# Gating the later quad placements, the gate transposes, the logit sum matrix and the score-bank waits in a two-layer attention and expert kernel

## What was changed

It has four parts.

1. In each attention stage's first batch, SyncE waits, before it places quad 1, until all twelve DMAs of quad 0 have landed; so does GpSimd in the first attention stage (in the second it places no quad but 0).
2. In each expert stage's first batch the gates are transposed behind the fifth hidden tile and not behind the sixth (k == ST + 1; ST is 3), on TensorE and in the ScalarE copy that follows.
3. PAIR, the 32x16 matrix of ones and zeros that sums the high and low logits, is made once at the kernel's start and not at the start of each expert stage.
4. The score units go head by head: TensorE waits for the maxima of one bank before it writes that bank, then for those of the other; VectorE reads in the same order.

```diff
         def first_stats_dve(dve):
+            dve.wait_ge(ident_in, 16)
+            dve.tensor_tensor(PAIR[:], IDENT[0:2 * NR, 0:NR], IDENT[0:2 * NR, NR:2 * NR], ALU.add).then_inc(ms["zero"], 1)
             dve.wait_ge(ins, 16 * BATCHES)
...
-                PAIR = mb("PAIR", [2 * NR, NR])
...
-                            if k == ST + 2 and b == 0:
+                            if k == ST + 1 and b == 0:
                                 gates_in(s)
...
-                    dve.wait_ge(ms["zero"], 4 * occ + 3)
-                    dve.tensor_tensor(PAIR[:], IDENT[0:2 * NR, 0:NR], IDENT[0:2 * NR, NR:2 * NR], ALU.add).then_inc(ms["zero"], 1)
+                    dve.wait_ge(ms["zero"], 1 + 3 * occ + 3)
...
                 def router_sum(pe, r):
                     pe.wait_ge(ms["logits_in"], r + 1)
-                    pe.wait_ge(ms["zero"], 4 * occ + 4)
+                    pe.wait_ge(ms["zero"], 1)
...
-                            if k == ST + 2 and b == 0:
+                            if k == ST + 1 and b == 0:
                                 gates_transposed(s)
...
+                def placed_first(eng):
+                    for part in "qk":
+                        eng.wait_ge(A[f"placed_{part}0"], 16 * 6)
...
+                            if (a, r) == (0, 1):
+                                placed_first(sp)
                             sp.wait_ge(A["lo"], nth(a, 2 * (r // 2)) + 1)
                             place_q(sp, r, 0)
...
                         if x[0] == "PLACE" and (first_layer or x[2] == 0):
                             a, r = x[1:]
                             n = 2 * (r // 2) + 1
+                            if (a, r) == (0, 1):
+                                placed_first(pool)
...
-                            for pr, qt, c0 in parts:
-                                n = (qt + 1) * P
-                                for h in range(2):
+                            for h in range(2):
+                                for pr, qt, c0 in parts:
+                                    n = (qt + 1) * P
                                     z, src = 4 * y + 2 * pr + h, PS[:, b0 + h, c0:c0 + n]
                                     dve.tensor_tensor_reduce(out=src, in0=src, in1=MKB[:, SEQ - n:], scale=-1.0,
...
-                            if i >= 2:
-                                pe.wait_ge(A["smax"], maxima(i - 2))
...
-                            for pr, qt, c0 in parts:
-                                n = (qt + 1) * P
-                                for h in range(2):
+                            for h in range(2):
+
+                                if i >= 2:
+                                    pe.wait_ge(A["smax"], maxima(i - 2) - (READS[(i - 2) % NU] // 2 if h == 0 else 0))
+                                for pr, qt, c0 in parts:
+                                    n = (qt + 1) * P
                                     z = 4 * y + 2 * pr + h
                                     mm = pe.matmul(PS[:, b0 + h, c0:c0 + n], QZ[0:MAXROW, z, qt * P:(qt + 1) * P],
```

More of the change, by code:

```diff
@@ L140, in kernel_program @@
         IDENT = sb(top, "IDENT", [P, P])
+        PAIR = sb(top, "PAIR", [2 * NR, NR])
         ln_stats = sem("ln_stats")
```

## What the kernel has to compute

```python
x = x + 0.5 * _L0_ffn_ref(_layernorm(x), ...)     # gated FFN, width 688, weights looked up in a 16-entry table
x = x + _L0_attn_ref(_layernorm(x), ...)          # 16 heads of 16, causal, ALiBi bias
x = x + 0.5 * _L0_ffn_ref(_layernorm(x), ...)
x = x + 0.5 * _L1_ffn_ref(_layernorm(x), ...)     # experts
x = x + _L1_attn_ref(_layernorm(x), ...)          # 16 query heads, 4 key heads, rotary, causal
x = x + 0.5 * _L1_ffn_ref(_layernorm(x), ...)     # experts
# experts: 2 shared and 16 routed, each of width 176, all computed for every token
scores = sigmoid(flat @ centroids.T) + bias
vals, idx = top_k(scores, 4)                      # gating: vals at idx, 0 elsewhere, divided by their sum
out = flat + shared(flat) + sum_e gating[e] * (relu(flat @ w1[e] + b1[e]) @ w2[e] + b2[e])
```

## The kernel as it stood

| what | value |
|---|---|
| time, median of 3 (lowest, highest) | 1361.3 us (1360.93, 1363.84) |
| the profiled execution: its time, its span | 1361.17 us, 1359.3 us |
| busy in the span: PE, DVE, ACT, POOL | 94%, 61%, 45%, 37% |
| chain that ended last: PE, DVE, issue, ACT, POOL, DMA | 81%, 6%, 5%, 3%, 2%, 1% |
| mean granted TensorE clock | 0.979 of full speed |

### Its profile

One profiled execution on the slowest core, in us unless ns is written; L12 is line 12 of the kernel. 1 busy time (PEld: TensorE's weight loads), 2 busy tenths in 40 slices (PEclk: granted clock), 3 DMA queues, 4 the chain that ended last, 5 costly groups with the idle time before them and its releaser, 6 DMA issues.

```text
span 1359.3 us, 20721 instructions
## 1 busy us (share of the span) xinstructions
PE 1278.4 (94%) x7216; PEld 974.4 (72%) x7216; DVE 830.9 (61%) x2243; ACT 616.8 (45%) x1119; POOL 497.6 (37%) x480
## 2 busy tenths in 40 slices
PE   6999889999999989999999979999998899999997
PEld 4688656666678868787888866666665778878785
DVE  8856598888647753444544369887873754443422
ACT  3543245546534544443544414444545554444442
POOL 0243523333122424454444453233301444354443
PEclk9999989999999999999999989999999899999999
DMA  7300444333131012332222223111103322222232
GB/s 191 61 1 1 61 59 66 53 66 58 21 133 66 1 54 85 111 99 79 73 82 72 87 60 98 37 36 33 40 14 133 109 81 69 85 66 78 72 99 93
DMA packets 57304, 94.57 MB, mean 70 GB/s; under 512 B 13329, under 2 KB 18321, under 8 KB 57009
## 3 DMA queue, kind: packets, MB, share of 16 engines
q1 hardware_dynamic: 51504, 83.64, 22.1%
q0 software_dynamic: 5120, 9.12, 4.2%
q10 hardware_dynamic: 576, 0.50, 0.2%
HBM read 70.54 MB, written 2.36 MB: 54 GB/s over the span
## 4 chain that ended last, share of the span: by engine, by line
PE 81%; DVE 6%; issue 5%; ACT 3%; POOL 2%; DMA 1%; ACTq 0%; SPq 0%; POOLq 0%; DVEq 0%
PE PS L236 16%; PE PS L227 12%; PE PS L228 11%; PE PS L229 11%; PE PS L237 8%; PE PS L1786 5%; PE PS L1758 5%; PE PS L1736 5%; ACT PT L1551 2%; PE PS L479 2%; DVE PS L1622 2%; POOL HLM L1026 2%; PE PS L201 1%; DVE MASKS L450 1%; PE PS L1770 1%
## 5 line engine op out<-in xcount | busy, mean ns | idle before, releaser
L1026 POOL TENSOR_TENSOR HLM<-HFM,HHM 128x512 fp32r<-128x512 f32 x176 | 233.4, 1329 | 274.9 <-ACT HHM L987 152.6
L1104 DVE TENSOR_TENSOR HFM<-HR,GB 128x512 f32<-128x512 f32 x176 | 146.3, 837 | 301.7 <-POOL HLM L1026 274.8
L236 PE MATMUL PS<-W,HHM 128*128 128x512 f32 (+1 forms) x800 | 296.8, 405 | 10.7 <-POOL HLM L1026 10.0
L1551 ACT ACTIVATE PT<-PS 128x512 f32<-128x512 f32 (+1 forms) x352 | 177.4, 557 | 173.9 <-PE PS L1770 137.1
L1622 DVE CUSTOM_DVE_ANT_0 PS<-PS,MKB 128x128 f32<-128x128 f32 (+3 forms) x512 | 234.1, 522 | 26.1 <-PE PS L1736 26.0
L974 ACT ACTIVATE HR<-PS,B 128x512 f32<-128x512 f32 (+1 forms) x200 | 137.4, 687 | 228.1 <-PE PS L229 225.6
L237 PE MATMUL PS<-W,HLM 128*128 128x256 f32 (+1 forms) x800 | 225.0, 281 | 0.0
L236 PEld LDWEIGHTS PS<-W,HHM 128*128 128x128 f32 (+1 forms) x800 | 151.4, 189 | 57.5 <-POOL HLM L1026 20.3
L227 PE MATMUL PS<-XH,W 128*128 128x512 f32 (+1 forms) x400 | 159.3, 398 | 1.1 <-DVE W L616 0.9
L228 PE MATMUL PS<-XH,W 128*128 128x512 f32 (+1 forms) x400 | 159.1, 398 | 0.0
L229 PE MATMUL PS<-XL,W 128*128 128x512 f32 (+1 forms) x400 | 158.9, 397 | 0.0
(11 more groups left out here) (157 smaller groups left out, 2123.9 us busy)
## 6 DMA issues: line engine op xcount, KB each, us to landing
GB<-gates SPq DMA_DIRECT2D x64, 256.0 KB, 3.2
RAW<-in_m_w SPq DMA_DIRECT2D x50, 256.0 KB, 5.9
QZ<-QKH SPq DMA_DIRECT2D x124, 64.0 KB, 2.8
GB<-gates SPq DMA_DIRECT2D x32, 224.0 KB, 2.8
GB<-gates SPq DMA_DIRECT2D x32, 192.0 KB, 2.8
KS<-QKH POOLq DMA_DIRECT2D x80, 64.0 KB, 3.8
GB<-gates SPq DMA_DIRECT2D x32, 160.0 KB, 2.5
GB<-gates SPq DMA_DIRECT2D x32, 128.0 KB, 2.9
```

Of the source, the lines that this page charges most:

```text
L236: pe.matmul(PS[:, 4 + j, :].rearrange("p (a n) -> p a n", a=2), h_hi[:, tok], w, start=first, stop=False)
L1026: pool.tensor_tensor(HL[0:w, k % 2, :], h_tile(k), HH[0:w, k % 3, :].bitcast(F32), ALU.subtract).then_inc(ms["hl"], 1)
L1104: dve.tensor_tensor(HF[:, k % 2, :], HR[:, k % HRN, :], GB[:, n % NG, :], ALU.mult).then_inc(ms["h"], 1)
L1551: act.activation(PT[:, m % RING, 0:w], PS[:, st_bank(m), 0:w], ACT.Exp, scale=0.25).then_inc(A["exp"], 1)
```

## Timing with the edit

New time over old: 0.9953, so close to no change.

The changed kernel takes 1354.49 us (median of five, 1353.49 to 1355.91) where the kernel before takes 1361.3 us. The ratio is 0.9953, with a 95% interval of 0.9941 to 0.9964: 0.47% faster, clear of the noise, 6.8 us.

A forecast was written before the change was run, and what follows sets the result against it. TensorE, busy 94% of the span and 81% of the chain, bounds the kernel, so only its waits can be won: +2.5 - 1.8 - 2 - 1.6 - 3.1 = -6.0 us, so 1355.3; allowing for other waits 1356.0, between 1351.0 and 1360.5.

The forecast's parts named there:

- First attention, held-back copies: Start of the first attention: first score 2.5 us earlier, but LRS at 172.6, not 169.71; about 2.5 us lost overall.
- Second attention, same gate: Start of the second attention: TensorE's 5.9 us wait for QZ shrinks, with no GpSimd copies behind it; 1.8 us won.
- Score banks, one wait each: TensorE's 12.0 us of waits for the maxima, most at the two attention starts where nothing is won; 2 us won.
- First experts: First expert stage: TensorE stands 1.7 us for gates, broadcast gates come 1.6 us sooner, HLM wait shrinks by both; 1.6 us won.
- Second experts: Second expert stage: the 1.6 us wait for PAIR goes and the transposes give as much again; 3.1 us won.

## Looking back

### Why the prediction was right in its sum, and where its steps missed

The kernel went from 1361.3 to 1354.5 us; 1356.0 was forecast, between 1351.0 and 1360.5. The gain is a sum of small ones, of which three carry it: separate waits for the two score banks (3.1 us by the traces), the ready-made logit sum matrix (PAIR) and earlier gates at the second expert stage (3.3 us), and a TensorE clock that stayed up at the first expert stage (about 2.7 of the 2.8 us there). They outweigh a loss of 3.1 us in the first attention.

- **First attention, held-back copies: forecast a loss of 2.5 us, measured 3.1.** The forecast was that the first score comes 2.5 us earlier, but that GpSimd's late copies hold up the layer norm's root (LRS), for which VectorE waits. Right in mechanism and nearly in size. The first score comes 2.5 us earlier. GpSimd then issues 18 copies behind the gate and makes LRS at 172.87 us instead of 169.71; VectorE idles 5.8 us for it. With the gate taken out the first attention ended 3.4 us earlier; with the gate kept and LRS moved ahead of the last twelve copies it ended 3.2 us earlier and the kernel took 1350.5 us. The gate itself earned nothing in the first attention even then, since without it that attention ended as early: its 2.5 us went in a wait of 3.4 us for the row of maxima, whose DMA came behind the late copies.

- **Second attention, same gate: forecast a gain of 1.8 us, measured 0.3.** This step failed. It was that, as in the first attention, the other quads' copies slow down the last one of quad 0, here by 1.8 of the 5.9 us for which TensorE waits for the placed queries (QZ). But SyncE's copies of quad 1 were not issued until 804.90 us in the kernel before, 1.1 us after the last of quad 0's (803.81). That last copy landed 4.4 us after its issue; after the change, with quad 1's copies held back until it had landed, it took 4.1 us. So quad 1's copies cost it about 0.3 us, and the wait is still 5.7 us.

- **Score banks, one wait each: forecast 2 us, measured 3.1.** Right in mechanism, and too small. Away from the two starts TensorE's waits for the row maxima fell from 2.4 to 0.7 us in the first attention and from 2.5 to 0.5 in the second. The forecast had most of the 12.0 us of these waits at the starts, with nothing won there; it was 7.1 us, and of the other 4.9 us 3.7 went. At the start of the second attention the waits fell too, from 2.8 to 1.3 us, and indeed nothing was won: from its first score to its first product with V it took 29.7 us before and after. With one joint wait put back, the first attention was 1.4 us longer again, and the part of the second between its first and last product with V about 1.9 us longer than in two kernels with separate waits and as many stretches of low clock. That kernel took 1358.7 us, 3.1 us more by the ratios; but half of the 3.3 us between the profiled executions was a low clock at the first expert stage, so the close agreement is in part luck.

- **First experts: forecast 1.6 us from a shorter wait, measured 2.8, for another reason.** The step that failed is that TensorE's wait for the first hidden tile multiplied by its gates (HLM is that tile's low part) shrinks by the 1.7 us for which TensorE stands for the gates and by the 1.6 us by which they come sooner. The gates' store was issued 1.3 us earlier, counted from the first logit sum. But the store to DRAM landed 3.0 us after its issue and not 1.6, and the first product with the broadcast gates came only 0.4 us earlier. TensorE's waits went from 4.0 us in one to 3.8 us in two. What the stage gained is the clock: with one wait of 4.0 us the granted clock was 0.56 to 0.59 from 504 to 512 us, behind it (so mostly at the lower of its two levels, 1.2 of 2.4 GHz), after the change it was 1.00. The kernel before with 14 matmuls of no use put into that wait kept 1.00 and ran this stretch 2.7 us faster, with the gates just as late. The Trainium skill, "TensorE: Matmul & The Clock Gate", section "What's actually happening", says that the clock is throttled by default and that activity releases it; the traces here agree, with 14 matmuls in a busy 4 us behind the empty wait and 22 behind the filled one. The forecast had no clock in it at all, though the profile shows a granted clock of 0.979.

- **The change does not assure that clock gain.** Five kernels had the gates transposed behind the fifth hidden tile. Two of them kept 1.00 there: the changed one, and that with LRS ahead, though it stood longer, 1.8 and 3.0 us. Three fell, one of these with the very waits of the changed kernel, 1.8 and 2.0 us; its stretch took 77.5 us instead of 75.8. The kernel with the gates put back to the sixth tile stood 4.0 us in one, as the kernel before did, and its clock was low for only about half as long. So the length of the waits does not settle it, and shorter waits don't prevent a fall. It fits with this that executions of one kernel differ by 1.6 to 6.0 us, and it is part of why the kernel without the gate on the copies, 3.4 us ahead at the end of the first attention, ended only 1 us ahead (1353.5 against 1354.5 us). How often each kernel falls at this place was not measured, as one execution of each was profiled. But all timed executions have a mean granted clock. It was 0.977 over 31 of the kernel before, 0.982 over five of the changed one, and 0.980 over seven with the gates put back to the sixth tile. So the clock was higher on the average too. Among the 31 executions of the kernel before, 0.001 more went with 0.77 us less; by that, the 0.004 gained are an estimate of 3 of the 6.8 us.

- **Second experts: forecast 3.1 us, measured 3.3.** Right in size. The forecast gave half to the wait for PAIR and half to the earlier gates. The wait of 1.6 us for PAIR went and the logit sums came 1.7 us sooner; the part behind became 1.6 us shorter. With the gates put back to the sixth tile that part was 1.1 us longer, so most of it is the gates' earlier place. The kernel before had a low clock here too, from 1060 to 1068 us, and it cost little: the kernel with the gates put back had none and was only 0.4 us shorter here (79.0 against 79.4 us), as TensorE then stood 1.3 us for the expert weights, which the slower TensorE of the kernel before did not. With PAIR made late again 1.2 us came back.

The errors nearly cancelled: 1.5 us too much at the second attention, and 1.2 us too little at the first experts plus 1.1 us at the score banks. The sum was forecast at 6.0 us and came to 6.6 in the traces. That the sum was so near is in part luck.

### What to carry to other kernels

Before holding back transfers so that a first one lands sooner, list what the issuing engine has to do behind them: here 9 us of issues stood before one 1 us operation, and VectorE paid for it, not the queue. Where several readers free several banks, wait bank by bank and let the reader go in the same order; here that took away 3.7 of 4.9 us of waits and won about 3. And price a TensorE wait with the clock behind it: one of 4 us cost another 2.7, which even matmuls of no use, put into the gap, gave back. At the second expert stage the same matmuls won nothing, because the clock fell at another place; so the whole kernel gained only about 3 us from them (ratio 0.9978).

### What the runs showed of the hardware

- **The clock after near-equal waits.** In two kernels with waits of 1.8 and 2.0 us at the same instructions the granted clock was 1.00 in one and 0.74 and 0.83 (two stretches of 4 us) in the other. In the kernel with the added matmuls it fell between 1040 and 1041 us, ahead of them, with TensorE busy 2.57 us of 1036 to 1040; in the kernel before, which stood for PAIR there just as long (1.6 us), it did not.

- **A store that took longer when it came earlier.** In all five kernels with the gates behind the fifth tile the first 32 KB store of the gates at the first expert stage landed 3.0 to 3.7 us after its issue; in all three with the sixth tile after 1.6 us; at the second expert stage it was 1.6 us in all eight. In the kernel before, one packet of instructions moved between 494 and 496 us, ahead of the store at 497.08; in the changed kernel it moved between 498 and 499, while the store issued at 497.37 was under way. That the one holds up the other is a guess; it wasn't tested.

- **VectorE beside GpSimd.** The layer norm's output (XN) for two tiles took 0.74 us while GpSimd was issuing copies, and 2.75 us while it added the bias to X (2.33 us); a small copy in the gates' chain took 0.20 us alone and 1.30 us beside GpSimd's HLM. The Trainium skill, "SBUF — State Buffer", section "Who interferes with whom", says that the two share a pair of ports which one instruction holds to its end; these rows agree. It is not what the first attention lost: in the kernel before XN ran beside the bias too and took 2.54 us.
